# Cross-attention scores on two row tiles of the TensorE array, two heads to a tile

## The edit

The keys of a head pair now stand as a block diagonal of 2 x 77 columns on the pair's 64 rows (`k_hi`, `k_lo` are half as wide). Each of the three terms of a group is two matmuls of 64 rows and 154 columns, one on rows 0 to 63 and one on rows 64 to 127 of the array. The first pair of every group is written to bank 0 of `sc`, the second to bank 1, and a half tile's two groups lie one behind the other in each bank. The mask of a batch's first tile is added to each bank separately, still on the whole array. The heads now lie in `e` in another order, which `place_of` gives back when the values are weighed.

```diff
+    def place_of(g, h):
+        return g // 2 * 2 * HG + h // 2 * HG + g % 2 * 2 + h % 2
...
-        k_hi = st.sb("k_hi", [P, B, G, KEYS], F32R)
-        k_lo = st.sb("k_lo", [P, B, G, KEYS], F32R)
+        k_hi = st.sb("k_hi", [P, B, G, 2 * SK], F32R)
+        k_lo = st.sb("k_lo", [P, B, G, 2 * SK], F32R)
...
-                        last = act.activation(k_hi[part, :, g, h * SK:h * SK + SK],
+                        last = act.activation(k_hi[part, :, g, h % 2 * SK:h % 2 * SK + SK],
...
-                        found = slice(h * SK, h * SK + SK)
+                        found = slice(h % 2 * SK, h % 2 * SK + SK)
...
                     for g in (2 * half, 2 * half + 1):
-                        last = mm3(pe, sc[:, g % 2, 0:KEYS], q_hi[:, p % 2, g, cols], q_lo[:, p % 2, g, cols],
-                                   k_hi[:, b, g, :], k_lo[:, b, g, :], start=True, stop=not masked)
-                        if masked:
-                            last = pe.matmul(sc[:, g % 2, 0:KEYS].rearrange("p (h k) -> p h k", h=HG), c["ident_bf"][:, :],
-                                             mask[:, :].unsqueeze(1).to_broadcast([P, HG, SK]), start=False, stop=True)
+                        found = slice(g % 2 * 2 * SK, (g % 2 + 1) * 2 * SK)
+                        for term, (left_, right) in enumerate(((q_hi, k_hi), (q_hi, k_lo), (q_lo, k_hi))):
+                            for pair in range(2):
+                                part = slice(pair * 64, pair * 64 + 64)
+                                last = pe.matmul(sc[:, pair, found], left_[part, p % 2, g, cols], right[part, b, g, :],
+                                                 start=term == 0, stop=term == 2 and not masked)
+                        for pair in range(2 if masked else 0):
+                            last = pe.matmul(sc[:, pair, found].rearrange("p (h k) -> p h k", h=2), c["ident_bf"][:, :],
+                                             mask[:, :].unsqueeze(1).to_broadcast([P, 2, SK]), start=False, stop=True)
                     last.then_inc(scored, 1)
...
-                                             probs_t[0:SK, m % 2, head, :], start=True, stop=True)
+                                             probs_t[0:SK, m % 2, place_of(g, h), :], start=True, stop=True)
```

## What the kernel has to compute

```python
Q = q @ Wq.T + bq                 # (2, 2048, 512)
K = k @ Wk.T + bk                 # (2, 77, 512), from ctx_1024
Q_ = Q.reshape(B, Sq, H, D_HEAD).transpose(0, 2, 1, 3)
K_ = K.reshape(B, Sk, H, D_HEAD).transpose(0, 2, 1, 3)
scores = einsum('bhqd,bhkd->bhqk', Q_, K_) / D_HEAD ** 0.5
if use_causal_mask:               # layer 0 only
    scores = where(tril(ones((Sq, Sk), bool)), scores, -1e9)
sim = softmax(scores, axis=-1)
att = einsum('bhqk,bhkd->bhqd', sim, V_)
```

## Where the time went without the edit

| | |
|---|---|
| median of 3 runs | 3820.21 us (3818.5 to 3820.89) |
| the profiled execution | 3821.99 us, span 3820.3 us |
| granted TensorE clock, mean | 0.97 |
| TensorE matmuls | busy 3578.4 us (94%), 21224 instructions |
| TensorE weight loads | busy 2635.7 us (69%), 21224 instructions |
| VectorE | busy 1880.9 us (49%) |
| ScalarE | busy 1452.3 us (38%) |
| GpSimd | busy 1218.9 us (32%) |
| score matmuls (high x high, high x low, low x high) | 256 each; 88.0, 79.3 and 79.2 us busy |

### Profiler output for the unedited kernel

One profiled execution on the slowest core, in us unless ns is written; L12 is line 12 of the kernel. 1 busy time (PEld: TensorE's weight loads), 2 busy tenths in 40 slices (PEclk: granted clock), 3 DMA queues, 4 the chain that ended last, 5 costly groups with the idle time before them and its releaser, 6 DMA issues. The chain is left out here.

```text
span 3820.3 us, 56432 instructions
## 1 busy us (share of the span) xinstructions
PE 3578.4 (94%) x21224; PEld 2635.7 (69%) x21224; DVE 1880.9 (49%) x3918; ACT 1452.3 (38%) x2688; POOL 1218.9 (32%) x928
## 2 busy tenths in 40 slices
PE   7996999999979978999999999978999869999999
PEld 6885788888858864455445545537888758888887
DVE  5774333333322238666666666626777623333332
ACT  4775311111122213555555555553565431111111
POOL 3775500000001102455453454545555333000000
PEclk9998999999989987999999999989999989999999
DMA  3333311111125554133123213122222133000000
GB/s 97 117 109 100 115 54 45 44 45 44 45 77 201 193 165 100 39 85 90 48 69 95 68 48 88 29 83 62 67 78 78 42 92 101 33 33 33 33 33 22
DMA packets 227189, 286.68 MB, mean 75 GB/s; under 512 B 26342, under 2 KB 109798, under 8 KB 226944
## 3 DMA queue, kind: packets, MB, share of 16 engines
q1 hardware_dynamic: 223296, 278.14, 24.2%
q10 hardware_dynamic: 3648, 5.24, 0.5%
HBM read 173.49 MB, written 109.31 MB: 74 GB/s over the span
## 5 line engine op out<-in xcount | busy, mean ns | idle before, releaser
L991 ACT ACTIVATE sa_pt<-sa_sc 128x512 f32<-128x512 f32 (+3 forms) x1280 | 607.6, 536 | 500.1 <-PE sa_sc L1052 491.9
L440 DVE CAST ff_h_hi<-ff_act_out 128x512 fp32r<-128x512 f32 x256 | 147.5, 576 | 932.4 <-ACT ff_act_out L423 932.4
L423 ACT ACTIVATE ff_act_out<-ff_up,vector_columns 128x512 f32<-128x512 f32 x256 | 176.6, 690 | 1119.8 <-PE ff_up L79 1119.8
L953 DVE TENSOR_REDUCE sa_part_max<-sa_mp 128x1 f32<-128x512 f32 x768 | 482.4, 683 | 155.8 <-PE sa_mp L1040 155.2
L1040 PE MATMUL sa_mp<-sa_ks,sa_qs 96*128 96x512 f32 (+3 forms) x1280 | 476.4, 391 | 37.2 <-DMA sa_qs<-qk 21.4
L1052 PE MATMUL sa_sc<-sa_qs,sa_ks 97*128 97x512 f32 (+3 forms) x1280 | 490.8, 402 | 6.0 <-ACT sa_pt L991 5.7
L1052 PEld LDWEIGHTS sa_sc<-sa_qs,sa_ks 97*128 97x128 f32 x1280 | 238.8, 190 | 294.2 <-ACT sa_pt L991 151.8
L77 PE MATMUL ff_up<-ff_x_hi,ff_w_hi 128*128 128x512 f32 x1024 | 402.5, 393 | 38.4 <-POOL ff_w_lo L299 30.4
L77 PE MATMUL ff_acc<-ff_w_hi,ff_h_hi 128*128 128x512 f32 x1024 | 402.3, 393 | 0.0
L79 PE MATMUL ff_up<-ff_x_hi,ff_w_lo 128*128 128x512 f32 x1024 | 402.0, 393 | 0.0
L78 PE MATMUL ff_up<-ff_x_lo,ff_w_hi 128*128 128x512 f32 x1024 | 401.5, 392 | 0.0
(11 more groups left out here) (171 smaller groups left out, 6403.3 us busy)
## 6 DMA issues: line engine op xcount, KB each, us to landing
sa_ks<-qk SPq DMA_DIRECT2D x93, 256.0 KB, 4.3
sa_qs<-qk SPq DMA_DIRECT2D x93, 256.0 KB, 4.6
norm_t<-at_zt SPq DMA_DIRECT2D x64, 256.0 KB, 2.9
ff_x_raw<-norm_t SPq DMA_DIRECT2D x64, 256.0 KB, 6.0
ff_w_raw<-in_L_w SPq DMA_DIRECT2D x64, 256.0 KB, 2.7
ff_y<-y_a SPq DMA_DIRECT2D x16, 1024.0 KB, 6.0
qk<-qkv_hi SPq DMA_DIRECT2D x16, 1024.0 KB, 4.2
qk<-qkv_lo SPq DMA_DIRECT2D x16, 1024.0 KB, 6.5
```

The costliest lines, as they stand in the source:

```text
L423: act.activation(act_out[:, j % 2, :], up[:, j % 2, :], ACT.Gelu, bias=b1[:, j:j + 1]).then_inc(gelu_done, 1)
L440: dve.tensor_copy(h_hi[:, j % 4, :], act_out[:, j % 2, :]).then_inc(hi_done, 1)
L953: dve.tensor_reduce(found, mp[:, i % MP, 0:width], AX_X, ALU.max).then_inc(item_read, 1)
L991: act.activation(pt[:, g % PT, h, start:CH], sc[:, (g * HG + h) % SC, start:CH], ACT.Exp, scale=SCALE).then_inc(exp_done, 1)
```

## Expected

The prediction took TensorE to bound both cross-attention stages: 3820 - 19 for side-by-side loads + 45 for shape changes = 3846 us, slightly less for what is hidden, so 3843 us, range 3795 to 3915.

## On the chip

Run time stayed within half a per cent, up by 0.38%.

| | before | after |
|---|---|---|
| median of 7 runs each | 3819.68 us (3815.49 to 3820.89) | 3833.58 us (3832.01 to 3836.75) |
| profiled execution, span | 3820.3 us | 3832.4 us |
| granted clock, mean | 0.97 | 0.965 |
| TensorE matmuls | 3578.4 us, 21224 | 3596.5 us, 22000 |
| TensorE weight loads | 2635.7 us, 21224 | 2630.5 us, 22000 |

The change made the kernel slower: the ratio is 1.0038, 95% interval 1.0027 to 1.0049, or 13.9 us by the medians.

The account below looks back on a forecast made before the run.

Parts of the forecast that it names:

- TensorE sets the pace in both stages: Cross-attention stages: TensorE is busy 75 of 80 us in the first, 98 of 100 us in the second; VectorE has more slack.
- The loads are the floor: Score matmuls: 128-column weight loads take about 0.115 us each, so a side-by-side pair takes about 0.115 us instead of 0.14.
- The 3910 us: Score pairs: if the two tiles' loads run one behind the other, a pair takes 0.23 us, adding 69 us; some 3910 us.
- 768 pairs give 19 us back: Scores of both cross-attention stages: with side-by-side loads, 768 matmuls turned into pairs save 0.025 us each, 19 us.
- 0.35 us for both changes of shape: Around one score half: entering and leaving row tiles costs 0.35 us, set against a 0.20 us load gap after column tiles.
- The 45 us of shape: Both cross-attention stages: 128 score halves times 0.35 us cost 45 us, of which the first stage's waits may hide a few.

## Afterwards

### Why the change made the kernel slower, and why the prediction was right

The kernel became 13.9 us slower (3833.58 against 3819.68 us, ratio 1.0038, interval 1.0027 to 1.0049). The main cause is the change of TensorE's array shape, into row tiles and back to the whole array, around the score halves of the second cross-attention stage. There the profiled execution lost 6.6 of its 12.1 us, counted from the start of the self-attention to the last score. The granted clock on that way is 0.97 before and after, and 1.00 from 2700 to 2800 us in both, so the clock does not explain it. A test of the shape alone agrees: one 64-row matmul of two columns put ahead of each of the 128 score halves of the kernel before cost 12.4 us more than the same matmul on 128 rows, and 0.28 us at each half of the second stage for the way in and the way out together.

In the changed kernel a half of that stage takes 0.18 us longer, and the other half of a tile 0.13 us. Its six pairs start 0.11 us apart instead of 0.14 and save about 0.17 us. So by subtraction the two changes of shape cost 0.30 to 0.35 us there; why that is a little more than 0.28 is open.

The second part of the loss, 5.3 us, lies in the ends of the two stages, from the last score matmul to the feed-forward ("drains"). They are 2.6 and 2.7 us longer, at granted clocks of 0.53 and 0.75 where the kernel before had 0.68 and 0.80. The remaining parts are 0.9 us ahead of the first score, 1.0 us in the first stage's scores and 1.7 us less between the first drain and the self-attention. The lower clock goes with the scores on row tiles: with them in both stages no execution of 13 had a mean clock above 0.968, and of 48 without them none was below 0.969, among them those with the extra 64-row matmul and those with the 154-column matmuls on the whole array. With the row tiles in the first stage alone, whose steps are as long as before, the kernel still took 3824.66 against 3817.52 us. In eight profiled kernels the drains are longer the lower their clock, roughly in order; that the clock makes them longer, and not a longer drain the clock lower, is not shown.

Point by point, the forecast being 3843 us in a range of 3795 to 3915, with 0.63 for slower:

- **TensorE sets the pace in both stages, so what scores cost it mostly reaches the end.** Right for the second stage: with the row tiles there alone the kernel took 3830.67 against 3817.52 us. Not so for the first: the stretches around its scores are as long as before (2.25 and 2.25, 1.78 and 1.77 us).
- **The loads are the floor: a pair takes 0.115 us if the two tiles load side by side, 0.23 us if not.** Right, and side by side it was: 0.11 us a pair. The same 154-column matmuls on the whole array took 0.22 us for two, and 3845.64 us in all. So halving the columns could not halve the time; it gave 0.03 us of 0.14. The 3910 us that the forecast gave to loads one behind the other does not follow from its terms: 3820 + 69 is 3889, and with 45 for the shape it is 3934.
- **768 pairs give 19 us back.** The size per pair was right (0.025 forecast, 0.03 measured).
- **0.35 us for both changes of shape, from the 0.20 us without a weight load behind the column tiles.** Right in kind and about right in size: 0.28 us in the test, 0.30 to 0.35 us in the changed kernel. The Trainium skill, page TensorEngine Tiling (Array Packing), section Key Properties, says that a change of the tiling mode drains the engine; the trace agrees, with no weight load for 0.17 us ahead of the first pair and a first matmul behind the scores of 0.51 instead of 0.40 us.
- **The 45 us of shape are owed at all 128 halves, and the first stage's waits hide a few.** This term was mis-sized. In the first stage a half pays 0.16 to 0.18 us: one half goes on to column tiles, where the shape changed before too, and the other begins behind a wait for VectorE. The pairs give about as much back. It is not hidden in the waits, which are 12.0 us before and 12.7 us after over 21 steps. In the second stage, 64 halves at 0.155 us on average are 9.9 us. The wait for ScalarE's copy of the turned rows took up some of that (5.9 us before and 4.1 after over 21 of the 32 steps), and 6.6 us arrived at the last score.
- **What the forecast left out.** It has no term for the drains or the clock, which hold 5.3 us. For the second stage the mechanism was right, and the net of 23 us for both stages was too high for the 6.6 us that came of it; that the total lies nearer, at 13.9 us, is in part luck.

### What to carry to other kernels

Before going to row tiles, count the changes of array shape and price them from the trace: here two changes cost 0.28 to 0.35 us, and six pairs per visit give back only 0.17. Count only the changes that are new: a stop that is there already, for another shape or another engine, took one of the two in the first stage. Halving the columns of a matmul helped here only down to the time of its weight load, 0.11 us for 128 columns of four bytes, so look at the distance between loads ahead of that between columns. An estimate from these figures, by division, is that a visit to the tiles pays from ten to thirteen pairs on; no run had more than six. Look at the granted clock of the whole execution too: it fell from 0.971 to 0.966 with the scores on row tiles.

### What the runs showed of the hardware

- Two row tiles load and stream side by side: two loads of 64 rows and 128 columns and two matmuls of 154 columns every 0.11 us, against 0.22 us for the same two on the whole array.
- The engine does not need the program to alternate between the tiles. With three matmuls for one tile ahead of three for the other, the fourth started beside the first, and the kernel took 3833.52 us, the time of the alternating one (3833.58). The Trainium skill, page TensorE: Matmul & The Clock Gate, section Part 3: Packing small matmuls — row/col tiling, has it that matmuls start and end in program order; here the measurement decides, and between two row tiles they did not start in that order. Ends are modelled in a trace, so about them the runs show nothing.
- A weight load on the whole array for a matmul of two columns delayed the next matmul by 0.11 us, and 128 of them cost 5.6 us (3823.11 against 3817.52).
- The mean granted clock was 0.966 and 0.967 in the two kernels with all scores on row tiles, 0.969 in the two with one stage's, and 0.971 to 0.972 in the four with none.
